# An adaLN transformer block in float32: order of first loads, equal score halves, own banks for the last output units, and earlier W2 sums

### Which function is being tuned?

```python
mod = (silu(c) @ wmod).reshape(8, 6, 1, 512)
sa, ca, ga, sb, cb, gb = mod[:, 0], ..., mod[:, 5]      # ga, gb kept at least 0.25 away from 0
h = layernorm(x) * (1 + ca) + sa
x = x + ga * attention(h)                                # q, k with rotary on half of each head, causal softmax, wo
h = layernorm(x) * (1 + cb) + sb
x = x + gb * (relu(h @ W1 + b1) @ W2 + b2)
```

### What does the change do?

The loads at the start come in another order: the first rows of x ahead of c, the store of the first statistics ahead of the q, k and v weights, one DMA a weight block in place of four; ScalarE and VectorE split the q weights first and the k weights after the first chunk's own work. Score row blocks of over 512 keys are computed as two equal halves, one in each of two banks, in place of 512 and the rest. The last four output units have a bank each (7, 6, 4, 5) and their residuals are added in another order. The first two W2 sums are made on GpSimd in steps 19 and 23 of the last up batch, with the second one at another place in memory.

```diff
-    "w2_f32": [163, 171, 81, 89], "s1_f32": 115, "s2_f32": 123, ...
+    "w2_f32": [163, 171, 81, 89], "s1_f32": 115, "s2_f32": 99, ...
+def score_halves(tile, i):
+    n = (i + 1) * P
+    if n <= 512:
+        return tile[:, 0:n]
+    return tile.rearrange("p (c x) -> p c x", c=2)[:, :, 0:n // 2]
+
+def in_halves(row, i):
+    return row if i < 4 else row.rearrange("p (c x) -> p c x", c=2)
...
+        y_ps = [bank(7), bank(6), bank(4), bank(5)]
...                                          # SyncE
+            def load_weights(j):
+                sp.dma_start(weight_stage[:, j], t["wqkv"][j].rearrange("(k p) n -> p k n", p=P)).then_inc(weights_in[j], 16)
...
+            load_xn(0)
             for kb in range(KB):
                 sp.dma_start(c_cols[:, kb, :], ...)
-            load_xn(0)
             load_wmod(0)
             sp.dma_start(ident[:], t["ident"]).then_inc(ident_in, 16)
             load_xt(0)
-            for j in range(3):
-                for kb in range(KB):
-                    sp.dma_start(weight_stage[:, j, kb, :], t["wqkv"][j, kb * P:(kb + 1) * P, :]).then_inc(weights_in[j], 16)
             store_stats(0)
+            load_weights(0)
             load_stats(0)
-            load_xn(1)
+            load_weights(1)
+            load_weights(2)
             sp.dma_start(cos[:], t["cos"]).then_inc(tables_in, 16)
             sp.dma_start(sin[:], t["sin"]).then_inc(tables_in, 16)
+            load_xn(1)
             load_xt(1)
...                                          # TensorE
                     if n == 0:
-                        pe.wait_ge(weights_lo, 2)
+                        pe.wait_ge(weights_lo, 1)
                 if n == 0 and s == 2:
                     pe.wait_ge(weights_lo_pool, 1)
+                if n == 0 and s == 6:
+                    pe.wait_ge(weights_lo, 2)
...
-                for c in range(0, (i + 1) * P, 512):
-                    end = min((i + 1) * P, c + 512)
-                    ins = three(pe, s_ps[n % 2][:, c:end], ..., k[par][:, 0, c:end], k[par][:, 1, c:end], True, True)
+                pieces = 1 if i < 4 else 2
+                width = (i + 1) * P // pieces
+                for c in range(pieces):
+                    keys = slice(c * width, (c + 1) * width)
+                    ins = three(pe, s_ps[n % 2][:, c * 512:c * 512 + width], ..., k[par][:, 0, keys], k[par][:, 1, keys], True, True)
...
-            for u in range(8 * B - 4, 8 * B):
+            pe.wait_ge(pT_lo_done, SLOTS * HEADS)
+            for n, u in enumerate(range(8 * B - 4, 8 * B)):
                 for h in range(H):
-                    output(u, h, 1 - u % 2, 2 * HEADS, u - 1 if u > 8 * B - 4 else u)
+                    output(u, h, y_ps[n], 2 * HEADS, 8 * B - 4)
...                                          # ScalarE
+            weights_high(0)
             modulation(0)
-            weights_high(0)
-            weights_high(1)
             for kb in range(KB):
                 normalised(0, kb)
+            weights_high(1)
             weights_high(2)
...                                          # VectorE
-            modulation(0)
             for kb in range(KB):
                 centre(0, kb)
             weights_low(0)
-            weights_low(1)
+            modulation(0)
             for kb in range(KB):
                 hT_low(0, kb)
+            weights_low(1)
...
-            for u in range(8 * B - 4, 8 * B):
-                residual(u, 1 - u % 2)
-                f = u - (8 * B - 4)
-                if f < 2:
-                    for m in range(KB):
-                        affine(f, m)
-                    for m in range(KB):
-                        h2T_low(f, m)
+            for f in range(2):
+                for m in range(KB):
+                    affine(f, m)
+                for m in range(KB):
+                    h2T_low(f, m)
+                for n in range(2 * f, 2 * f + 2):
+                    residual(8 * B - 4 + n, y_ps[n])
...                                          # GpSimd
+            def w2_sums(step):
+                if step == 19:
+                    pool.wait_ge(a_done, STEPS * (B - 1) + 16)
+                    for j in (2, 3):
+                        pool.wait_ge(w2_in[j], 16)
+                    quarters(s1_f32, w2_f32[2], w2_f32[3], ALU.add, s1_made)
+                if step == 23:
+                    pool.wait_ge(s1_made, 4)
+                    pool.wait_ge(w2_in[0], 16)
+                    quarters(s2_f32, s1_f32, w2_f32[0], ALU.subtract, s2_made)
...
                     if step % 4 == 3:
                         differences_2_4(b * HALF_I + step // 4)
-            pool.wait_ge(a_done, STEPS * B)
-            for j in (2, 3):
-                pool.wait_ge(w2_in[j], 16)
-            quarters(s1_f32, w2_f32[2], w2_f32[3], ALU.add, s1_made)
-            pool.wait_ge(s1_made, 4)
-            quarters(s2_f32, s1_f32, w2_f32[0], ALU.subtract, s2_made)
+                    if b + 1 == B:
+                        w2_sums(step)
```

More of the change, by code:

```diff
@@ L752, in scores @@
                 rows_ = slice(i * P, (i + 1) * P)
-                for c in range(0, (i + 1) * P, 512):
-                    end = min((i + 1) * P, c + 512)
-                    ins = three(pe, s_ps[n % 2][:, c:end], q[par][:, 0, rows_], q[par][:, 1, rows_],
-                                k[par][:, 0, c:end], k[par][:, 1, c:end], True, True)
+                pieces = 1 if i < 4 else 2
+                width = (i + 1) * P // pieces
+                for c in range(pieces):
+                    keys = slice(c * width, (c + 1) * width)
+                    ins = three(pe, s_ps[n % 2][:, c * 512:c * 512 + width], q[par][:, 0, rows_], q[par][:, 1, rows_],
+                                k[par][:, 0, keys], k[par][:, 1, keys], True, True)
                 ins.then_inc(scores_done, 1)
@@ L790, in attend, with output @@
                       pT_hi[:, c % TURNED, c0:], pT_lo[:, c % TURNED, c0:], j == 0, j == 4 * group + 3).then_inc(pv_done, 1)
-            def output(u, h, bank_, groups, units):
+            def output(u, h, out_ps, groups, units):
                 b, j = divmod(u, 8)
@@ L800, in output @@
                         pe.wait_ge(x1_done, units)
-                ins = three(pe, o_ps[bank_], wo_hi[:, h, m * P:(m + 1) * P], wo_lo[:, h, m * P:(m + 1) * P],
+                ins = three(pe, out_ps, wo_hi[:, h, m * P:(m + 1) * P], wo_lo[:, h, m * P:(m + 1) * P],
                             oT_hi[b % 2][:, h, c * CW:(c + 1) * CW], oT_lo[b % 2][:, h, c * CW:(c + 1) * CW],
@@ L808, in statistics @@
                 pe.wait_ge(made, f + 1)
+                if 2 <= f < 4:
+                    pe.wait_ge(x1_done, 8 * B)
                 pe.matmul(stat_ps(f), mean_of[:], tmp(f)["hi"][:], start=True, stop=False)
@@ L857, in parts @@
                     g = slot // SLOTS
-                    output(u, h, bank_, 2 * (g - 1) + 1 if bank_ == 1 else 2 * (g - 1), u if u > 8 * (B - 1) else u - 1)
+                    output(u, h, o_ps[bank_], 2 * (g - 1) + 1 if bank_ == 1 else 2 * (g - 1), u if u > 8 * (B - 1) else u - 1)
             modulation(0)
@@ L924, in weights_high @@
                 hi = wv_hi[:] if j == 2 else wqk_hi[:, :, j * D:(j + 1) * D]
-                act.wait_ge(weights_in[j], 16 * KB)
+                act.wait_ge(weights_in[j], 16)
                 act.activation(hi, weight_stage[:, j], ACT.Copy, scale=1.0 / DH if j == 0 else 1.0).then_inc(weights_hi, 1)
@@ L988, in exps @@
                 n, par = g * NT + i, g % 2
-                width = (i + 1) * P
                 act.wait_ge(max_done, n + 1)
@@ L997, in exps @@
                     act.wait_ge(inv_done, NT * (g - 1))
-                act.activation(probs[:, p_column(i):p_column(i + 1)], s_ps[n % 2][:, 0:width], ACT.Exp,
+                act.activation(in_halves(probs[:, p_column(i):p_column(i + 1)], i), score_halves(s_ps[n % 2], i), ACT.Exp,
                                bias=neg_max[:, par, i:i + 1], scale=-1.0, accum_out=row_sum[:, par, i:i + 1]).then_inc(exp_done, 1)
@@ L1212, in _ @@
                                 act.wait_ge(s3_made, quarter + 1)
+                                if quarter == 0:
+                                    act.wait_ge(combo_lo_made, 3)
+                                    act.wait_ge(s4_made, 4)
                                 combo_high(4, w2_f32[0], quarter)
@@ L1310, in maxima @@
                     dve.wait_ge(mask_in, 16)
-                s = s_ps[n % 2][:, 0:(i + 1) * P]
-                dve.tensor_tensor_reduce(out=s, in0=s, in1=mask[:, (NT - 1 - i) * P:], scale=-1.0, scalar=-3.0 * MASKED, op0=ALU.add,
+                s = score_halves(s_ps[n % 2], i)
+                dve.tensor_tensor_reduce(out=s, in0=s, in1=in_halves(mask[:, (NT - 1 - i) * P:], i), scale=-1.0, scalar=-3.0 * MASKED, op0=ALU.add,
                                          op1=ALU.min, accum_out=neg_max[:, g % 2, i:i + 1]).then_inc(max_done, 1)
@@ L1343, in attended_low, with residual @@
```

(6 more changed lines are left out.)

### What did one profiled run look like?

One profiled execution on the slowest core, in us unless ns is written; L12 is line 12 of the kernel. 1 busy time (PEld: TensorE's weight loads), 2 busy tenths in 40 slices (PEclk: granted clock), 3 DMA queues, 4 the chain that ended last, 5 costly groups with the idle time before them and its releaser, 6 DMA issues.

```text
span 2726.2 us, 34526 instructions
## 1 busy us (share of the span) xinstructions
PE 2627.7 (96%) x12424; PEld 2172.3 (80%) x12424; DVE 1669.5 (61%) x2842; ACT 1237.5 (45%) x2251; POOL 1229.4 (45%) x802
## 2 busy tenths in 40 slices
PE   3999999998999999999889999999999899999999
PEld 1787888877888888888777888888887688888887
DVE  4454555438777777777655545444534866677676
ACT  2333333347666666666443333333333444444443
POOL 2333334448777777777455545454534220011110
PEclk7999999999999999999899999999999999999999
DMA  5987888843333333333256546554575677777775
GB/s 179 224 189 147 179 186 184 172 131 90 110 114 114 116 113 116 117 114 103 90 199 221 189 162 223 203 202 164 203 248 207 207 276 252 238 249 245 257 254 173
DMA packets 260970, 488.08 MB, mean 179 GB/s; under 512 B 45744, under 2 KB 82864, under 8 KB 260800
## 3 DMA queue, kind: packets, MB, share of 16 engines
q1 hardware_dynamic: 260800, 485.89, 58.2%
HBM read 284.35 MB, written 201.46 MB: 178 GB/s over the span
## 4 chain that ended last, share of the span: by engine, by line
PE 85%; DVE 5%; DMA 3%; ACT 2%; issue 2%; POOL 2%; SPq 1%; ACTq 0%; DVEq 0%; POOLq 0%
PE banks L334 27%; PE banks L336 26%; PE banks L335 26%; PE banks L773 4%; ACT probs L998 1%; DVE x_res L1350 1%; DVE pT_lo L1332 1%; DMA x1T<-x_res 1%; PE banks L696 1%; POOL w_s L1660 0%; POOL w L1660 0%; DMA ln_stats<-mean_rstd 0%; DMA qk_rows<-qk_stage 0%; DMA operand<-a_operands 0%; DVE x_out L1473 0%
## 5 line engine op out<-in xcount | busy, mean ns | idle before, releaser
L1602 POOL TENSOR_SCALAR probs<-probs,inv_sum 128x384 f32<-128x384 f32 (+5 forms) x256 | 387.1, 1520 | 207.3 <-DVE inv_sum L1319 203.9
L1115 ACT ACTIVATE operand_hi<-operand 128x512 fp32r<-128x512 f32 x448 | 281.1, 632 | 324.0 <-PE banks L336 288.1
L1451 DVE TENSOR_TENSOR operand_lo<-operand,operand_hi 128x512 fp32r<-128x512 f32 x448 | 327.9, 751 | 163.6 <-ACT operand_hi L1115 160.4
L334 PE MATMUL banks<-h2T_hi,w_hi 128*128 128x512 f32 x1024 | 398.8, 389 | 2.2 <-DVE h2T_lo L1423 1.2
L336 PE MATMUL banks<-h2T_hi,w_lo 128*128 128x512 f32 x1024 | 399.1, 390 | 0.0
L335 PE MATMUL banks<-h2T_lo,w_hi 128*128 128x512 f32 x1024 | 398.9, 390 | 0.0
L334 PE MATMUL banks<-operand_hi,w_combo_hi 128*128 128x512 f32 x896 | 351.3, 392 | 14.7 <-DVE operand_lo L1451 14.4
L336 PE MATMUL banks<-operand_hi,w_combo_lo 128*128 128x512 f32 x896 | 350.1, 391 | 0.0
L335 PE MATMUL banks<-operand_lo,w_combo_hi 128*128 128x512 f32 x896 | 350.0, 391 | 0.0
L1092 ACT ACTIVATE a_stage<-banks,b_columns 128x512 f32<-128x512 f32 x256 | 173.1, 683 | 258.3 <-PE banks L336 242.8
L1667 POOL TENSOR_SCALAR x_out<-x_out,mod_columns 128x1024 f32<-128x1024 f32 x32 | 65.2, 2057 | 439.2 <-DMA x_out<-x1T 439.1
(11 more groups left out here) (143 smaller groups left out, 5504.5 us busy)
## 6 DMA issues: line engine op xcount, KB each, us to landing
operand<-a_operands SPq DMA_DIRECT2D x224, 512.0 KB, 4.9
a_operands<-a_stage SPq DMA_DIRECT2D x64, 1024.0 KB, 4.7
a_operands<-a_stage SPq DMA_DIRECT2D x64, 768.0 KB, 3.9
qk_rows<-qk_stage SPq DMA_DIRECT2D x128, 256.0 KB, 4.2
xn<-in_x SPq DMA_DIRECT2D x16, 1024.0 KB, 6.2
xt<-in_xT SPq DMA_DIRECT2D x16, 1024.0 KB, 8.4
v_rows<-v_stage SPq DMA_DIRECT2D x64, 256.0 KB, 4.3
x_res<-in_xT SPq DMA_DIRECT2D x64, 256.0 KB, 2.6
```

The costliest lines, as they stand in the source:

```text
L334: pe.matmul(out, a_hi, b_hi, start=start, stop=False)
L1115: act.activation(op_hi[step % RINGS][:], operand[:, r % 4, step % 2, :], ACT.Copy).then_inc(op_hi_done, 1)
L1451: dve.tensor_tensor(op_lo[step % RINGS][:], operand[:, step // 2 % 4, step % 2, :], op_hi[step % RINGS][:].bitcast(F32), ALU.subtract).the ...
L1602: pool.tensor_scalar(p, p, inv_sum[:, g % 2, i:i + 1], None, ALU.mult).then_inc(norm_done, 1)
```

### What were the times without the change?

| what | value |
|---|---|
| median of 3 runs | 2726.89 us |
| profiled execution, its time | 2728.03 us |
| profiled execution, its span | 2726.2 us |
| TensorE matmul busy | 2627.7 us (96%) |
| TensorE weight loads busy | 2172.3 us (80%) |
| VectorE busy | 1669.5 us (61%) |
| ScalarE busy | 1237.5 us (45%) |
| GpSimd busy | 1229.4 us (45%) |
| mean granted TensorE clock | 0.989 |
| DMA, moved | 488.08 MB, mean 179 GB/s |

### Did it help?

Change in run time: -0.38%.

The changed kernel takes 2716.28 us (median of 6 runs, 2714.89 to 2716.96) beside 2726.49 us for the kernel before on the same chip: a ratio of 0.9962, 95% interval 0.9949 to 0.9975. It is faster by 10.2 us, where 27 us were forecast. The profiled execution took 2714.89 us, with a span of 2713.1 us, 13.1 us under the span before. In it TensorE is busy for 2625.5 us (97% of the span), VectorE 1651.9, ScalarE 1237.6 and GpSimd 1222.9 us, at a mean granted TensorE clock of 0.990: the work is that of before, and the gaps are what changed.

The account below looks back on a forecast made before the run. TensorE is busy 96% of the span, so only its gaps and own columns can shorten the end. Terms of 11, 12, 2 and 2 us sum to 27 of 2726.89, so 2700 us, with 2688 to 2713 for 8 in 10.

Parts of the forecast that it names:

- the start: First projection's 29.6 us wait for hT_lo: statistics store lands some 9 us earlier, one weight split leaves; 11 us counted.
- the down stage: TensorE's 14.4 us wait for operand_lo: two of four W2 sums move into the last up batch; 12 us gained.
- own banks: Last output units: the 7.2 us wait for x_res goes, but TensorE then meets h2T_lo; 2 us counted.
- the scores: Score row blocks of 640 keys: 47 ns less, 96 times, 4 us modelled; 768 and 896 unchanged; 2 us counted.
- the two large terms: The predicted gains at the start, 11 us, and in the down stage, 12 us.
- about 10 us go: Down stage: of the 14.4 us operand_lo wait about 10 us vanish, the part for first operands stays; low clock some 2 more.
- some of it returns: Start: of about 12 us gained, part returns as a wait for V's low half, whose weights come last; 11 counted.
- The way to a slower end: GpSimd's sums delay the last batch's differences, later chunk 1 loads delay the second projection: over 27 us, near 2735; slower 0.04.

### Why the forecast of 27 us was wrong, and where 10 us came from

The forecast was 2700 us, faster by 27 us: 11 at the start, 12 in the down stage, 2 from own banks, 2 from the scores. Measured were 10.2 us. The direction held, the size did not. The main cause is the same in the two large terms: the chain that was cut was found rightly, but something else that the same wait needs came almost as late, and the forecast priced the wait as if it would vanish with the first. In the down stage it was the load of x1, which in the kernel before had landed only 2.3 us ahead of GpSimd's last sum, so that a gap of 7.2 us became one of 8.2 us. At the start it was the second chunk's q rows, stored 3.8 us later after the first projection than before. In the two traces, compared by the starts of the same matmuls (13.1 us in all there), the kernel gained 4.7 us net at the start, 4.1 us from the third chunk through attention, nothing between attention and the up stage, 0.5 us in the up stage and 4.1 us at the beginning of the down stage.

- **Down stage, 12 us forecast, 4.1 measured (1.6 to 4.1 in the five kernels with early sums and x1 loaded late): the largest miss.** The step that failed is "about 10 us go" of TensorE's wait for low halves of operands, once two of GpSimd's four W2 sums are moved. The sums did leave the chain, and the last up batch had room for them. But VectorE's product sum waits for GpSimd's bias, the bias needs x1 as well, and that 2 MB load was issued at 2100.5 us, because it stands in SyncE's list behind operand loads that wait for VectorE, and landed 8.9 us later. So TensorE's long gap was 8.2 us after the change and 7.2 us before. What was gained came from two shorter waits for VectorE's subtractions, 1.9 us each, which the forecast did not tell apart from the long one. In the kernel before, this load was hidden: it landed at 2119.9 us, and GpSimd was busy with sums until 2122.2 us. With the load put three operand loads earlier the gap fell to 3.6 us and the stretch gained 8.8 us instead of 4.1; the rest of the gap was then an operand load of 12.5 us beside it. With the sums alone put back, the stretch gained 0.7 us and the waits were those of before.
- **Start, 11 us forecast, 4.7 measured.** The step to the first projection was nearly right: the store of statistics landed 9.2 us earlier (about 9 forecast), one weight split of 3.3 us left the chain, 2.3 us were lost again in the load behind the store, and the first projection began 10.4 us earlier (7.5 to 10.4 in the six executions with the new start). What failed is the size of "some of it returns": it was put at about 1 us and expected as a wait of the first projection for V's low half. TensorE did not wait for V's low half there. But the split that left the chain and V's low half now stand on VectorE and GpSimd ahead of the second chunk's statistics, whose store was issued 9.2 us after the first projection instead of 4.6. So the first q rows, behind it in SyncE's list, were stored 29.9 us after the first projection instead of 26.1, their stage buffers came free late, and TensorE waited 2.8 us for ScalarE (0.4 before), 1.1 us for the second chunk's operand, and then ran at a granted clock of 0.5 for 3.4 us: 5.7 us lost in all. That the two splits are what makes the statistics late is read from the traces; no run put them back alone. With the 2 MB load of the second block of modulation weights (wmod) taken out of SyncE's list ahead of those stores, the rows were stored 25.7 us after the first projection and the loss was 1.8 us. With the whole old start put back the first projection began at 57.0 us, the statistics were stored 4.6 us and the rows 26.1 us after it, 1.1 us were lost in the second chunk, and the kernel took 0.9980 of the time before, against 0.9962 with the change.
- **Own banks, 2 us forecast, -0.4 measured.** The mechanism was right: the wait for the residuals (x_res) went, and TensorE met the low half of the up stage's operand (h2T_lo, 3.6 us) and W1's low half (3.2 us), which came when VectorE, GpSimd and ScalarE were done. TensorE finished the units 9 us earlier and lost all of it within the next 35 matmuls. With the old banks put back the kernel took 0.9952 of the time before, no worse than with own banks.
- **Scores, 2 us forecast, 3.6 measured.** With the old pieces put back, the stretch that holds attention gained 0.5 us, where the change gained 4.1 and no other kernel here less than that. The forecast took 47 ns for each of 96 products of a 640-key block, 4 us by modelled ends, counted blocks of 768 and 896 keys as unchanged, and halved the sum. From each block's first matmul to the next work, 640 keys saved 3.1 us, 768 lost 1.4 and 896 saved 0.8, so a total near the forecast came about by terms that it did not have; about 1 us of the 3.6 is not traced to the blocks.
- **The way to a slower end**, that sums on GpSimd hold up the last batch's differences and later loads hold up the second chunk: the first half did not happen (the up stage gained 0.5 us). The second chunk was held up, for 5.7 us, less than the start had gained, but not by a late load of x: VectorE took up its statistics straight after the k split, without a wait.

What is not settled: why the tiny stores of statistics take some 7 to 13 us to land, and whether they themselves hold back the q rows. No run took them away.

### What carries over to other kernels?

Before a wait is written off as gained, look up everything else that the waiting instruction's releaser needs, and when each would be there: the second latest, not zero, is the new end of the wait. A transfer in an in-order issue list is as late as the waits of the entries before it, so a load whose time was hidden by a slow engine has to be moved forward together with the work that hid it. Work that is moved off one chain stands in front of the next thing on its engine, and what waits for that has to be looked up too. An engine that arrives earlier at a stage which other engines feed gains only as much as those come earlier.

### What did the runs show of the hardware?

A product with 128 moving columns costs TensorE more than half of one with 256: 275 and 282 ns by modelled ends, and 0.28 and 0.35 us for three of them, from the first start to the next work, where one step takes 0.15 us with 320 columns and 0.23 with 512. Two equal halves of 640 keys beat 512 and 128 by 0.09 us a block; for 768 keys 512 and 256 were ahead of two halves, by 0.02 us (1.13 and 1.15 us a block, medians).

VectorE's subtraction with two operands in SBUF took 2.6 times as long while GpSimd was adding. In the kernel after, ten took 16.57 us while GpSimd worked from 2082.5 to 2099.6 us, and two took 1.28 us afterwards (timeline of VectorE):

```profile
2083.54 16.57 DVE L1478 TENSOR_TENSOR operand_lo<-operand,operand_hi 128x512 fp32r<-128x512 f32 x10 [0.37 <-ACT operand_hi L1139]
...
2114.77 1.28 DVE L1478 TENSOR_TENSOR operand_lo<-operand,operand_hi 128x512 fp32r<-128x512 f32 x2
```

The Trainium skill's page "SBUF — State Buffer", in its section on SBUF's two separate sides, says that VectorE (with two SBUF inputs) and GpSimd take one port pair in turn, each for a whole instruction. This trace agrees, with 1.66 us an operation beside 0.64. By this, each sum moved out of the start of the down stage also gives VectorE its speed back. The trace shows that too: in the kernel before, GpSimd's sums run until 2122 us and the subtractions up to there take 1.7 us each, and the waits of 1.7 us that TensorE had twice before the long gap, at 2112.5 and 2117.6 us, are gone after.

Four stores of statistics, of 1 KB each in four-byte pieces, landed late: in the kernel after, 7.5 us after the last was issued at the start, and 9.2 us in the second chunk, where the DMA engines moved little (33 GB/s from 45 to 60 us, 77 GB/s from 60 to 70). The Trainium skill's page "DMA: Bandwidth & Descriptors", in its rules for kernel authors, says that a last dimension which is not contiguous becomes one descriptor an element. The trace agrees in the count: it has 1088 DMA packets of four bytes for the second chunk's four stores, which hold 1024 elements. But the number of pieces does not account for the time, since these packets run from 55.6 to 57.4 us and the landing is seen at 65.4 us, 8.0 us after the last of them. Before the change the first chunk's stores sent theirs from 25 to 26.5 us, when the weight loads' packets had ended, and landed at 33.6 us; after it, from 17 to 18.2 us, and at 24.4 us.
